# A graph-network kernel: when TensorE sums placed edges, and what ScalarE copies first

## The chip, the cores and the metric

One core of a Trainium2 chip runs the whole program. The metric is the device time of one execution in microseconds (us). The kernel before takes 7880.6 us, the median of 3 runs (7878.4 to 7893.92).

## What is computed

Four graph layers run one after the other over 6250 nodes with 64 features each and 200000 edges (src, dst), which are sorted by dst. Each layer adds its result to x:

```python
h = relu(layernorm(x))
x = x + attention(h)      # score of an edge: exp(clip(k[src] . q[dst])), 4 heads; weighted sums of v[src] by dst
x = x + graph_conv(h)     # xw[src] * norm, summed by dst
x = x + edge_mlp_gru(h)   # relu of two node terms and an edge term, summed by dst, then a gated unit
x = x + light_conv(h)     # h[src] / sqrt(outdeg), summed by dst
```

So every layer gathers a row for each edge by its source and sums rows by destination. The first layer is called the attention layer here; the second and the fourth are the linear layers, since they only sum gathered rows.

## The kernel before

**Tiles and groups.** Nodes lie in 49 tiles of 128, edges in chunks of 128. A step handles one chunk against one tile of destinations; U = 4 steps make a group and R = 4 groups a round. GpSimd (POOL) gathers the 128 rows of each chunk from memory by an indirect DMA (`edge_pool`, L461), 4 for a group. The landed rows of a group have one of R = 4 places in `gat`. A group's gathers wait for three things: the stored table, the place of the group four before (count `used` in the attention layer, `agg` in the linear layers), and the group's indices in `idx`, which ScalarE copies (L487) in `next_indices` for four groups ahead once the rows of the present group have landed.

**The attention layer** has 101 rounds. In one group TensorE (PE) fetches destination rows by one-hot products (`dst_rows`, L783), turns the next group's one-hots (`turn_onehot`, L771; it waits for VectorE's `one_hot` L525 of the same group), and sums the weighted messages of the group before (`sum_messages`, L755). VectorE (DVE) makes the next one-hots (L525), weighs the values (L1545, which frees a place in `gat`), multiplies queries by keys (L1774), adds sums to `acc` (L559), reduces (L1779) and clips (L1782). ScalarE (ACT) copies the turned one-hots (L1134), takes the exponential (L1137) and copies indices.

Beside this, segments of the rounds (`L0_SEGMENTS`) sort 51200 edges (400 chunks) by source tile for the linear layers. In the two segments `PLACE`, 25 rounds each, VectorE's `mark_slots` (L1635, L1636, L1639) makes one-hots of slots at the end of the groups k = 0 and k = 2 of a round, into buffer `b = k // 2`. TensorE's `place_edges` (L1268 to L1273) then sums them into a PSUM bank with 8 matmuls (L1271) that wait for `s_place`, the last of the marks; `mark_slots` waits for `s_placed`, so that its buffer has been read. Behind the second segment `close_window` ends the sum and ScalarE keeps it, and VectorE runs `map_rows`, a chain of small operations, before its next group.

**The linear layers** run 7 turns of 44 groups. The sorted edges need no gather: for a block of two steps `count_blocks` multiplies two one-hots into the PSUM bank `ps[:, 7]` (L640), ScalarE's `take` copies the block (L503) to `blk`, and TensorE multiplies `blk` by rows that lie in SBUF (L606). A group has two such blocks, and 16 of the 44 groups have two more, for which ScalarE also copies tile rows (L516). Between a group's two counts TensorE adds the gathered rows (`add_rows`, L591). ScalarE's order is written out by hand in `take_blocks`: first `next_indices` (it waits for the landing, L475 to L476), then each `take`, which waits for `made`, the count of that block.

Of the kernel before, what the change touches and what calls it, by code (L numbers as in the profile page):

```python
# [76 lines left out]
SG = 4  # L77
# [7 lines left out]
Q0 = [k + sum(MORE_AT[:k]) for k in range(GROUPS + 1)]  # L85
# [30 lines left out]
def build_gnn(nc, x, src, dst, attr, wq, bq, wk, bk, wv, bv, wo, bo, wf, bf, gamma, beta,  # L116
              w_gcn, b_gcn, w1t, b1, w2, b2, wiht, whht, bih, bhh, out):
    with ExitStack() as ctx:
# [351 lines left out]
        def wait_landed(eng, n, r, k):  # L470

            if n in (0, 2):
                eng.wait_ge(L[n]["land"][k], (r + 1) * 16 * U)
            else:
                for half in range(2):  # L475
                    eng.wait_ge(L[n]["land"][2 * k + half], (r + (1 + before_rounds(n))) * (16 * U // 2))  # L476
# [6 lines left out]
        def next_indices(act, n, i, k):  # L483

            wait_landed(act, n, i, k)
            act.wait_ge(s_bcc, NTAB)
            nc.scalar.copy(idx[:, k, :], sidx[:, bass.ds((i * R + k + R) * U, U)]).then_inc(L[n]["idx"], 1)  # L487

        def take_tiles(act, at):

            return nc.values_load_multi_w_load_instructions(  # L491
                offs[0:1, bass.ds(at + NMORE, SG)], engines=(mybir.EngineType.Activation,), min_val=0, max_val=(TILES - 1) * PIECES * D,
                skip_runtime_bounds_check_because="tiles are counted from none to all")[1]

        def take_blocks(act, n):

            s = L[n]
            rows_of, wide = split[n].rearrange("p t c -> p (t c)"), PIECES * D
            act.wait_ge(s_smap, 64 * (n // 2 + 1))

            def take(i, b):
                act.wait_ge(s["made"], i * BPT + (STEP_SLOTS * SG // 2 + b + 1))
                nc.scalar.copy(blk[:, b % 2, :], ps[:, 7, :]).then_inc(s["took"], 1)  # L503

            with act.Fori(0, TURNS) as i:
                d = 0
                for k in range(GROUPS):
                    next_indices(act, n, i * TURN + k // R, k % R)
                    for m in range(SG // 2):
                        take(i, Q0[k] * SG // 2 + m)  # L510
                    if MORE_AT[k]:
                        tiles = take_tiles(act, i * MORE + d * 2)
                        for m in range(SG // 2):
                            act.wait_ge(s["used"], i * (MORE // 2) + d + 1)
                            for e in range(2):
                                nc.scalar.copy(tile_rows[:, d % 2, e * wide:(e + 1) * wide], rows_of[:, bass.ds(tiles[2 * m + e], wide)])  # L516
                            take(i, (Q0[k] + 1) * SG // 2 + m)
                            d += 1
# [555 lines left out]
        def _(act):  # L1074
# [75 lines left out]
            first_indices(act, 1)  # L1150
            split_act(act, 1, y, q)
            take_blocks(act, 1)
            root_of_degrees(slice(2, 3))
            root(0)
# [39 lines left out]
            first_indices(act, 3)  # L1194
            split_act(act, 3, h, h)
            take_blocks(act, 3)


        @block.tensor
        def _(pe):  # L1200
# [62 lines left out]
                nc.tensor.matmul(window, zerob[:, 0:HALF], zero16, start=False, stop=True, skip_group_check=True).then_inc(s_window, 1)  # L1263

            def place_edges(w, i, k):
                if k % 2 == 0:
                    b = k // 2
                    pe.wait_ge(s_place, (i - PLACE[w][0]) * 2 + (w * (WCOLS // CPB) + b + 1))  # L1268
                    for c in range(CPB):
                        for half in range(2):  # L1270
                            mm = nc.tensor.matmul(ps[0:HALF, 7, half * 2 * P:(half + 1) * 2 * P], oh_r[b][:, half * HALF:(half + 1) * HALF, c],  # L1271
                                                  oh_pay[b][:, :, c::CPB], start=False, stop=False, skip_group_check=True)
                    mm.then_inc(s_placed, 1)  # L1273
# [6 lines left out]
            def map_steps(m):  # L1280
# [12 lines left out]
                if not own:  # L1293
                    pe.wait_ge(s_kept, WINDOWS + m + 1)
                    for b in range(NBLK):
# [3 lines left out]
            before_segment = {2: sum_tallies, 3: lambda: open_window(0), 4: lambda: open_window(1), 5: lambda: close_window(1), 7: sum_row_steps,  # L1299
                              8: lambda: map_steps(0), 9: lambda: map_steps(1), 10: lambda: map_steps(2), 11: lambda: map_steps(3), 12: lambda: map_steps(4)}  # L1300
            beside = {3: lambda i, k: place_edges(0, i, k), 4: lambda i, k: place_edges(1, i, k)}
            for segment, (first, end) in enumerate(L0_SEGMENTS):
                if segment in before_segment:
# [625 lines left out]
```

## Time and profile before

| what | value |
|---|---|
| median of 3 runs | 7880.6 us |
| the profiled execution's own time | 7890.17 us |
| its span in the trace | 7888.4 us |
| mean granted TensorE clock | 0.608 of full speed |
| busy: PE, PEld, DVE, ACT, POOL | 81%, 71%, 47%, 29%, 71% |
| attention layer's gathers (L461, `kv_rows`) | 1616, from 141.4 to 2310 us |
| linear layers' gathers (L461, `rows`) | 1232 each, 2451 to 4029 us and 6295 to 7865 us |

The span runs from the first to the last instruction; the execution's own time is 1.8 us longer. Busy shares are means over stages with different limits. PE is the matmul, PEld the weight load beside it. Idle time of an engine is listed with the event that ended it. The gathers of POOL are spans of the issuing instruction; the rows land later.

### The profile page before, as it was taken

To read this page: it belongs to the slowest core of one execution; us is meant where nothing else is said; L and a number is where in the kernel's file an instruction comes from. 1 tells how busy PE (TensorE), PEld (TensorE's weight loads), DVE (VectorE), ACT (ScalarE), POOL (GpSimd) and SP (SyncE) were. 2 spreads that over 40 slices of the span, in tenths; PEclk is the share of its full clock that TensorE was granted. 3 is DMA by queue.
4 is the path that set the end of the run, shared out by engine and by line. 5 is a ranking of instruction groups with operands and counts; after the bars stand their busy time and mean duration, and the time that the engine had idled before them with its cause. 6 is when DMAs were issued, how large, how long until landed. Compare 5 with 4: busy or idle time off the path is not lost.

```text
span 7888.4 us, 193299 instructions
## 1 busy us (share of the span) xinstructions
PE 6376.9 (81%) x51960; PEld 5605.0 (71%) x51961; DVE 3734.2 (47%) x10295; ACT 2322.9 (29%) x6289; POOL 5573.8 (71%) x5731
## 2 busy tenths in 40 slices
PE   6777788888775777777769999999999677777777
PEld 4777788888764555555559999999999555555555
DVE  5567666666655444444443333333333333333333
ACT  2111111111123444444432222222222344444433
POOL 3777777777754777777747777777777177777776
PEclk8555555555556777777765555555555567777776
DMA  2222222222211111111112222222222011111111
GB/s 67 63 64 60 62 60 59 59 60 59 61 54 35 41 41 41 40 41 41 41 34 40 40 39 40 39 39 39 40 39 39 22 40 41 41 41 41 41 41 44
DMA packets 459601, 360.14 MB, mean 46 GB/s; under 512 B 356514, under 2 KB 364969, under 8 KB 457417
## 3 DMA queue, kind: packets, MB, share of 16 engines
q0 software_dynamic: 183104, 282.04, 15.0%
q1 hardware_dynamic: 275945, 70.81, 4.4%
q8 instruction: 338, 5.54, 0.3%
q14 instruction: 214, 1.75, 0.1%
HBM read 340.25 MB, written 39.31 MB: 48 GB/s over the span
## 4 chain that ended last, share of the span: by engine, by line
PE 29%; DMA 18%; issue 17%; POOL 17%; DVE 10%; ACT 4%; ACTq 3%; DVEq 3%; POOLq 0%; SPq 0%
POOL gat L461 17%; DMA gat<-rows,idx 13%; PE ps L640 6%; PE ps L783 5%; DMA gat<-kv_rows,idx 5%; PE ps L591 4%; PE ps L606 4%; PE ps L755 3%; ACT acc L503 3%; PE ps L1271 3%; ACTq L491 2%; PE ps L409 2%; DVE acc L559 1%; DVEq L559 1%; DVE stage L1639 1%
## 5 line engine op out<-in xcount | busy, mean ns | idle before, releaser
L461 POOL DMA_INDIRECT gat<-rows,idx x4080 | 3922.8, 961 | 1632.4 <-issue 1078.1
L461 POOL DMA_INDIRECT gat<-kv_rows,idx x1616 | 1622.5, 1004 | 572.3 <-issue 478.2
L783 PEld LDWEIGHTS ps<-qy,oht 128*128 128x128 f32 x6464 | 1518.9, 331 | 79.5 <-issue 3.4
L755 PE MATMUL ps<-msg,oh 128*128 128x69 f32 (+1 forms) x6480 | 1504.3, 412 | 4.8 <-DVE msg L1545 2.7
L783 PE MATMUL ps<-qy,oht 128*128 x6464 | 1480.4, 410 | 1.8 <-ACT oht L1115 0.9
L755 PEld LDWEIGHTS ps<-msg,oh 128*128 128x128 f32 x6480 | 1471.2, 332 | 5.9 <-DVE msg L1545 2.9
L640 PE MATMUL ps<-acc 128*128 128x256 bf16 x3360 | 1048.8, 403 | 312.6 <-ACT acc L503 195.0
L503 ACT CAST acc<-ps 128x512 bf16<-128x512 f32 x1680 | 979.0, 583 | 1066.6 <-PE ps L640 1066.1
L591 PE MATMUL ps<-gat,oh 128*128 128x64 bf16 x7392 | 460.8, 224 | 567.8 <-DMA gat<-rows,idx 288.7
L688 DVE TENSOR_TENSOR acc<-acc 128x512 bf16<-128x512 bf16 x840 | 357.4, 426 | 1111.1 <-DMA gat<-rows,idx 945.0
L591 PEld LDWEIGHTS ps<-gat,oh 128*128 128x128 bf16 x7392 | 375.8, 125 | 659.0 <-issue 656.5
L606 PEld LDWEIGHTS ps<-acc 128*128 128x128 bf16 x12768 | 691.4, 115 | 201.4 <-issue 7.1
L559 DVE TENSOR_TENSOR acc<-acc,ps 128x69 f32 (+1 forms) x3248 | 693.1, 222 | 120.4 <-issue 6.1
L771 PE MATMUL ps<-identb,oh 128*128 128x128 bf16 x3240 | 503.8, 311 | 286.2 <-DVE oh L525 284.1
L606 PE MATMUL ps<-acc 128*128 (+1 forms) x12768 | 714.3, 217 | 5.3 <-ACT acc L503 5.2
L1859 DVE TENSOR_TENSOR prod<-ps,gat 128x256 f32<-128x256 f32 x404 | 171.6, 425 | 1145.1 <-DMA gat<-rows,idx 1097.8
L771 PEld LDWEIGHTS ps<-identb,oh 128*128 128x128 bf16 x3240 | 375.8, 154 | 338.1 <-DVE oh L525 327.6
L529 DVE TENSOR_TENSOR oh<-iota,dloc 128x512 bf16<-128x512 bf16 x616 | 262.7, 426 | 724.5 <-DMA gat<-rows,idx 715.7
L525 DVE TENSOR_TENSOR oh<-iota,dloc 128x512 f32<-128x512 f32 x810 | 559.6, 691 | 93.8 <-issue 64.9
L1134 ACT COPY oht<-ps 128x512 f32<-128x512 f32 x404 | 236.6, 586 | 1206.3 <-PE ps L771 1206.3
L640 PEld LDWEIGHTS ps<-acc 128*128 128x128 bf16 x3360 | 256.0, 123 | 456.9 <-ACT acc L503 338.8
L690 DVE TENSOR_TENSOR acc<-acc 128x1024 bf16<-128x1024 bf16 x840 | 575.2, 685 | 1.0
(365 smaller groups left out, 5898.6 us busy)
## 6 DMA issues: line engine op xcount, KB each, us to landing
gat<-rows,idx POOLq DMA_INDIRECT x4080
att<-attr_s SPq DMA_DIRECT2D x1620, 16.0 KB
gat<-kv_rows,idx POOLq DMA_INDIRECT x1616, 2.5
attr_s<-in_edge_attr SPq DMA_DIRECT2D x100, 250.0 KB
kv_rows<-stage SPq DMA_DIRECT2D x1, 1792.0 KB, 8.1
kv_rows<-stage SPq DMA_DIRECT2D x1, 1344.0 KB, 6.2
rows<-acc SPq DMA_DIRECT2D x1, 1344.0 KB, 6.3
rows<-qy SPq DMA_DIRECT2D x1, 1344.0 KB, 6.3
```

The source lines that it names most:

```text
L461: nc.gpsimd.indirect_dma_start(to[:, k, u, 0:width], None, table, bass.IndirectOffsetOnAxis(ap=idx[:, k, u:u + 1], axis=0)).then_inc(s["la ...
L503: nc.scalar.copy(blk[:, b % 2, :], ps[:, 7, :]).then_inc(s["took"], 1)
L525: ins = nc.vector.tensor_tensor(oh[:, kk, :, :], iota[:, :].unsqueeze(1).to_broadcast([P, U, P]), dloc[:, bass.ds(at, U)].unsqueeze(2).to_ ...
L559: ins = nc.vector.tensor_tensor(a, a, ps[:, 4 + bank, u * width:(u + 1) * width], ALU.add)
L591: mm = nc.tensor.matmul(to, ohp[:, k, :, u], gatp[:, k, u, m * D:(m + 1) * D], start=False, stop=False, skip_group_check=True)
L606: mm = nc.tensor.matmul(to, blk[:, b % 2, e * SUPER + half * P:e * SUPER + (half + 1) * P], rows_of(m), start=False, stop=False, skip_grou ...
L640: mm = nc.tensor.matmul(ps[:, 7, e * SUPER:(e + 1) * SUPER], ss[:, :, 2 * m + e], sd[:, :, 2 * m + e], start=True, stop=True)
L688: v.tensor_tensor(oh_ss[:, c % STEP_SLOTS, :].rearrange("p (n u) -> p n u", u=SG), iota8[:, 0:P, :], lo_s[:, bass.ds(at, SG)].unsqueeze(1) ...
L690: v.tensor_tensor(oh_sd[:, c % STEP_SLOTS, :].rearrange("p (n u) -> p n u", u=SG), iota8[:, :, :], dl_s[:, bass.ds(at, SG)].unsqueeze(1).t ...
L755: mm = nc.tensor.matmul(ps[:, 4 + k % 2, u * width:(u + 1) * width], oh[:, k, u, :], rhs(u), start=True, stop=True)
L771: mm = nc.tensor.matmul(ps[:, b, u * P:(u + 1) * P], ohv[:, kk, u, :, 1], identb[:, :], start=True, stop=True)
L783: mm = nc.tensor.matmul(ps[:, 2 + b, u * D:(u + 1) * D], oht[:, b, u, :], qf[:, bass.ds(places[u] * D, D)], start=first is None, stop=True ...
```

## The change

Two edits of two lines each; no instruction is added or removed.

```diff
@@ take_blocks (ScalarE, linear layers)
                 for k in range(GROUPS):
+                    take(i, Q0[k] * SG // 2)
                     next_indices(act, n, i * TURN + k // R, k % R)
-                    for m in range(SG // 2):
-                        take(i, Q0[k] * SG // 2 + m)
+                    take(i, Q0[k] * SG // 2 + 1)
                     if MORE_AT[k]:
@@ place_edges (TensorE, attention layer)
             def place_edges(w, i, k):
-                if k % 2 == 0:
+                if k % 2 == 1:
                     b = k // 2
                     pe.wait_ge(s_place, (i - PLACE[w][0]) * 2 + (w * (WCOLS // CPB) + b + 1))
```

TensorE in the attention layer, the first placing segment. Before, the 8 placing matmuls (L1271) stand right behind the message sums (L755) of group k = 0:

```order
L771 MATMUL ps<-identb,oh 128x128 x4
L763 REGISTER_ALU
L755 MATMUL ps<-msg,oh 128x69 x4
L1268 ISA
L1271 MATMUL ps<-stage 124x256 x8
L548 ISA
L548 TENSOR_LOAD tpk
L783 REGISTER_ALU
```

Now the destination rows (L783) of group k = 1 follow the sums of k = 0 directly, of which this is the end, and the placement stands behind the sums of k = 1:

```order
L783 REGISTER_ALU x2
L783 ISA
L783 MATMUL ps<-qy,oht 128x64
L771 MATMUL ps<-identb,oh 128x128 x4
L763 REGISTER_ALU
L755 MATMUL ps<-msg,oh 128x69 x4
L1268 ISA
L1271 MATMUL ps<-stage 124x256 x8
L548 ISA
L548 TENSOR_LOAD tpk
```

The placement moved by one group on PE, behind one more set of L783, L771 and L755; `mark_slots` on VectorE stays in groups k = 0 and k = 2.

ScalarE at the start of a turn of a linear layer (L487 copies indices, L503 takes a block; ISA rows hold waits). Before:

```order
L505 ISA
L487 ISA
L487 COPY idx<-sidx 128x4
L502 ISA
L503 CAST acc<-ps 128x512
L502 REGISTER_ALU
L503 CAST acc<-ps 128x512
```

and now:

```order
L505 ISA
L503 CAST acc<-ps 128x512
L476 ISA
L487 ISA
L487 COPY idx<-sidx 128x4
L502 REGISTER_ALU
L503 CAST acc<-ps 128x512
```

The first block's copy moved ahead of the index copy and of its wait for the landing; the second block's copy stays behind both.

## Rows read from the trace of the kernel before

**Rows 1.** Busy time of each engine in three stretches: ranking, then the two placing segments.

```profile
490.00:855.00 365.00, 266.85 (x1357) 259.93 (x1357) 283.35 (x814) 64.12 (x203) 282.21 (x272) 0.50 0.22 61
889.00:1397.00 508.00, 446.37 (x2214) 429.60 (x2215) 307.71 (x1015) 87.59 (x276) 378.05 (x375) 0.50 0.22 60
1397.00:1990.00 593.00, 518.63 (x2578) 497.76 (x2576) 356.90 (x1187) 102.96 (x323) 434.04 (x428) 0.51 0.21 59
```

Columns: stretch, us, then busy us (and instructions) of PE, PEld, DVE, ACT and POOL, the granted clock, the DMA share, GB/s.

**Rows 2.** Waits, 889 to 1990 us: total us, times, longest us.

```profile
POOL gat L461 <- issue: 236.2, 732, 2.0
POOL gat L461 <- DVE msg L1545: 40.4, 34, 2.5
PE ps L1271 <- DVE stage L1639: 135.1, 100, 2.0
POOL gat L461 <- ACT idx L487: 11.3, 37, 0.3
```

**Rows 3.** Waits of POOL, 2451 to 4029 us, the first linear layer.

```profile
POOL gat L461 <- issue: 341.6, 1121, 0.3
...
POOL gat L461 <- PE ps L591: 21.6, 71, 0.3
POOL gat L461 <- ACT idx L487: 11.9, 39, 0.3
```

**Rows 4.** Timeline, attention layer: start us, us, engine, line, operation, idle before.

```profile
1204.71 0.63 PE L771 MATMUL ps<-identb,oh 128*128 128x128 bf16 x4
...
1205.14 1.92 PE L755 MATMUL ps<-msg,oh 128*128 128x69 f32 x8
...
1206.94 0.67 DVE L1636 TENSOR_TENSOR stage<-stage,h 128x992 f16<-128x992 f16 x1
1206.99 1.43 POOL L461 DMA_INDIRECT gat<-kv_rows,idx  x1 [0.30 <-issue]
...
1208.19 0.68 DVE L525 TENSOR_TENSOR oh<-iota,dloc 128x512 f32<-128x512 f32 x1
1208.33 2.09 PE L1271 MATMUL ps<-stage 128*124 128x256 f16 x8 [1.27 <-DVE stage L1639]
...
1211.82 0.63 PE L771 MATMUL ps<-identb,oh 128*128 128x128 bf16 x4
...
1212.24 1.92 PE L755 MATMUL ps<-msg,oh 128*128 128x69 f32 x8
...
1213.96 1.90 PE L783 MATMUL ps<-qy,oht 128*128 x8
...
1215.66 0.63 PE L771 MATMUL ps<-identb,oh 128*128 128x128 bf16 x4
```

**Rows 5.** Timeline, PE and POOL at two chains of VectorE between segments.

```profile
1998.14 0.61 PE L771 MATMUL ps<-identb,oh 128*128 128x128 bf16 x4 [9.25 <-DVE oh L525]
...
1999.16 0.94 POOL L461 DMA_INDIRECT gat<-kv_rows,idx  x1 [10.51 <-issue]
...
2080.48 0.61 PE L771 MATMUL ps<-identb,oh 128*128 128x128 bf16 x4 [12.13 <-DVE oh L525]
...
2081.49 0.94 POOL L461 DMA_INDIRECT gat<-kv_rows,idx  x1 [0.86 <-issue]
```

**Rows 6.** Timeline, second linear layer, where PE lags furthest behind the landings.

```profile
7657.92 0.20 ACT L487 COPY idx<-sidx 128x4 int32 x1
...
7659.65 0.83 PE L591 MATMUL ps<-gat,oh 128*128 128x64 bf16 x12 [0.30 <-issue]
...
7665.70 0.94 POOL L461 DMA_INDIRECT gat<-rows,idx  x1 [0.30 <-issue]
```

**Rows 7.** Timeline, the last group of the second linear layer.

```profile
7867.07 0.72 PE L591 MATMUL ps<-gat,oh 128*128 128x64 bf16 x12 [0.27 <-DMA gat<-rows,idx]
7867.08 0.58 ACT L503 CAST acc<-ps 128x512 bf16<-128x512 f32 x1
7867.71 0.62 PE L640 MATMUL ps<-acc 128*128 128x256 bf16 x2
```

## The prediction

> **What bounds the kernel now.** I first read the busy time by stretch [rows 1]. In the placing segments PE is busy 446.37 of 508 us (88%) and POOL 378.05 us (74%), so by share alone PE would be the limit. But POOL's gathers never follow each other without a gap. The list of waits in the first linear layer shows it: 341.6 + 21.6 + 11.9 = 375.1 us of idle time ahead of gathers, none over 0.3 us [rows 3]. Over the 1231 gaps between its 1232 gathers that is 0.305 us each: what a gather costs besides its own duration, whoever is named as releaser. In the linear layers POOL waits for nothing else, and its gathers set the pace there.
>
> In the placing segments, 889 to 1990 us, the same sum is 236.2 + 40.4 + 11.3 = 287.9 us, with waits of up to 2.5 us [rows 2], over 375 + 428 = 803 gathers [rows 1]. The fixed gaps explain 803 x 0.305 = 244.7 us. The other 43.2 us are real waits of POOL: here something else sets the pace, and POOL's four places have run empty.
>
> The timeline of two groups says what [rows 4]. From L771 at 1204.71 to L771 at 1211.82 is 7.11 us, a group with a placement; from there to 1215.66 is 3.84 us, one without. A pair takes 10.95 us. POOL's pair, 8 gathers, now takes 8 x (812.09/803 + 287.9/803) = 8 x (1.011 + 0.359) = 10.96 us: POOL is kept at PE's pace. On PE, L1271 stands idle for 1.27 us until the last mark (L1639) is there, and 135.1 us in 100 such waits in all [rows 2].
>
> Last the ends of this stage [rows 5]. At 1999.16 POOL stood 10.51 us: VectorE's chain between two segments held PE's L771 for 9.25 us, and no place was left to gather into. At 2080.48 a longer hold (12.13 us) cost POOL only 0.86 us, that is 0.56 us over the fixed gap, since its places were full by then.
>
> **The change, part by part.**
>
> *The placement one group later.* The 8 matmuls (2.09 us) and their number stay. What goes is the 1.27 us wait: the marks of k = 0 end just before 1208.3, and the placement would now come only behind the sums of k = 1. What is late next is VectorE's one-hot of k = 1 (L525), which still stands behind the marks and ends at 1208.19 + 0.68 = 1208.87 [rows 4]. PE reaches L771 of that group sooner: without a placement L783 starts 1213.96 - 1212.24 = 1.72 us after L755, and L771 1215.66 - 1213.96 = 1.70 us after that, so at 1205.14 + 3.42 = 1208.56. With some 0.06 us for the signal (estimated from such starts in this trace), 0.37 us of wait come back. So PE's pair becomes 10.95 - 1.27 + 0.37 = 10.05 us. The sums L755 then find their messages as now, and the dst rows of k = 2 come 2 us later after the placement, which is within the 10.05.
>
> PE is then faster than POOL. A POOL pair with the fixed gaps alone is 8 x (1.011 + 0.305) = 10.53 us. So POOL sets the pace, its places stay filled, and the gain is 0.43 us per pair, not 0.90: over 803/8 = 100.4 pairs, 43.2 us, the same as the real waits above.
>
> The 1.011 is not fixed. A gather takes 0.94 us alone [rows 5] and 1.43 us beside the marks L1636 to L1639 [rows 4]. How they will meet when POOL leads can't be read from this trace, so I bound it. From above by the ranking stretch, where POOL leads beside heavy VectorE work: 282.21/272 = 1.038 us [rows 1], a pair of 8 x 1.343 = 10.74 us, gain 0.22 x 100.4 = 22 us. From below by the lone gather: 8 x 1.245 = 9.96 us, under PE's 10.05, so PE would bind and the gain be 0.91 x 100.4 = 91 us. I take 1.011, the same marks beside the same gathers. The Trainium skill, on the page "SBUF — State Buffer", section "Who interferes with whom", says that a `tensor_tensor` takes only the read interface shared with GpSimd, while descriptor generation needs the write one (there inferred). By that rule the marks would stretch no gather and the sum would be the one with 91 us; the 1.43 us row disagrees, so the trace decides.
>
> *The hold at 1999 us.* The last placement now comes behind the sums of the last group, so closing the window and VectorE's chain start up to 2.09 us later for PE, and the hold grows from 9.25 to about 11.3 us. That is under the 12.13 us which cost 0.56 us with full places. Gain: 10.51 - 0.30 - 0.56 = 9.65 us. If the places are empty again, nothing is gained here; a loss is bounded by the 2.09 us.
>
> *ScalarE in the linear layers.* The first block is copied without waiting for the landing. That wait was covered: TensorE needs the same landing for L591 between its two counts. In the last group L591 runs from 7867.07 to 7867.79 and the copy L503 from 7867.08 to 7867.66; the second count follows at 7867.71 [rows 7]. So L591 ends it, and nothing is gained even where no POOL work is left to hide it. Bounds at this tail: 0 to 0.2 us per layer, taken as 0.
>
> What pays is the index copy: 0.19 us of work that now waits for this group's first count and a copy of 0.58 us. It feeds POOL four groups ahead. At the deepest lag of PE it is done at 7657.92 + 0.20 = 7658.12, and the gather that uses that place starts at 7665.70, 7.6 us later [rows 6]. In the new order it comes behind the group's first count, which precedes L591 at 7659.65, so it is done by about 7659.65 + 0.58 + 0.19 = 7660.4, with 5.3 us left. POOL also waits for the end of this same L591 (7660.48) anyway. Cost 0. If this cover were gone, every late copy would stop POOL, which is the limit in these layers.
>
> *Sum.* 43.2 + 9.65 + 0 = 52.9 us less. On the profiled execution: 7890.2 - 52.9 = 7837.3. It is 9.6 us above the median of the runs, so for a median: 7880.6 - 52.9 = **7828 us**.
>
> **The rivals.**
>
> *PE paces the placing segments still, at its own new speed.* For it: PE's share of 88%. Also the Trainium skill, on "Perfetto Trace Analysis", section "Identifying the Most-Contended Engine", calls the engine with the highest occupancy the most contended one. Against it: the fixed gap makes POOL full at (1.011 + 0.305) x 8 = 10.53 us a pair, more than PE's 10.05. It needs gathers near 0.94 us. Then 91 + 9.65 = 100 us go: 7780 us.
>
> *Nothing is gained.* The one-hot L525 behind the marks holds L771 for as long as the marks held L1271. For it: both come from the same queue of VectorE. Against it: L525 ends only 0.31 us after PE would reach L771 [rows 4]. It needs a wait of 1.27 us in place of 0.37, and the hold at 1999 us as now: 7881 us.
>
> *Slower: the index copies run POOL dry in the linear layers.* The copy stands behind `made`, so it inherits PE's lag, and ScalarE serves two more copies in 112 groups of each layer. It decides from the point where the copy slips by more than 7.6 us. If then POOL stood in those 224 groups for one block copy and one index copy, 0.77 us, that is 172 us: 7828 + 172 = 8000 us. For it: POOL has no slack at all in these layers [rows 3]. Against it: 5.3 us remain at the deepest lag.
>
> **How the numbers follow.** 0.2% is 15.8 us, about what a measurement of this kernel can tell from no change. Forecast 0.76; PE paces 0.08; nothing gained 0.11, of which I give 0.02 to a small gain over 0.2%; index copies 0.05. So faster 0.86, same 0.09, slower 0.05. The range: upward, gathers of 1.038 us and no gain at the hold give 7880.6 - 22 = 7859, and 5 us for the spread of the runs makes 7864. Downward, half of the stretching gone (0.978 us, a pair of 10.26 us) gives 70 + 9.65 us less, 7801, and 3 us for the runs makes 7798.
>
> **What would show it.** Right: between 889 and 1990 us of the new trace, POOL's idle time is near 0.305 us a gather; L1271 waits for no mark; L771 waits some 0.4 us for L525 once a pair; the gap of 10.51 us is gone or near 1 us; the linear layers take 1578 and 1570 us as before, with no POOL wait over 0.3 us. Wrong: POOL waits over 0.3 us for L487 in the linear layers; L771 waits over 1 us in the placing segments; a mean gather far from 1.011 us there.

## The result and the profile after

The changed kernel takes 7794.45 us, the median of 4 runs (7785.27 to 7798.97); the kernel before, beside it on the same chip, 7879.5 us (7867.43 to 7893.92, 4 runs). The ratio is 0.989, with a 95% interval of 0.9871 to 0.9909. That is 85 us less, where 52.9 were forecast, and just outside the range (its lower end was 7798). The profiled execution took 7794.92 us, with a span of 7793.2 us: 95.3 us under the profiled one of before, which was itself 9.6 us over its median. The traces are read against that 95.3.

First the windows: the two placing segments, which now end near 1892 us, both together with their end, the first linear layer, the edge layer and the second linear layer. Columns as in [rows 1].

```profile
889.00:1397.00 508.00, 446.56 (x2419) 423.59 (x2417) 335.39 (x1118) 96.65 (x304) 386.09 (x401) 0.60 0.24 64
1397.00:1892.00 495.00, 431.38 (x2351) 410.00 (x2350) 324.61 (x1080) 93.46 (x295) 375.90 (x391) 0.60 0.24 65
889.00:1900.00 1011.00, 885.51 (x4802) 840.51 (x4799) 664.56 (x2210) 191.64 (x602) 767.86 (x799) 0.60 0.24 65
2361.50:3936.50 1575.00, 1156.53 (x17051) 906.22 (x17052) 763.26 (x1983) 643.91 (x1586) 1198.99 (x1232) 0.77 0.19 41
4014.00:6032.00 2018.00, 1966.71 (x9290) 1865.23 (x9290) 749.15 (x2418) 506.24 (x1615) 1525.47 (x1616) 0.50 0.23 39
6202.00:7770.00 1568.00, 1127.70 (x15373) 854.38 (x15374) 551.73 (x1145) 640.41 (x1586) 1192.56 (x1232) 0.72 0.19 41
```

Read the last bracket of each row. In the placing segments 792 gathers took 386.09 + 375.90 = 761.99 us of POOL, 0.962 us each; before it was 812.09/803 = 1.011 [rows 1]. The forecast had kept that number. The granted clock rose from 0.50 to 0.60 in the same stretch.

The waits between 889 and 1900 us, as in [rows 2]:

```profile
POOL gat L461 <- issue: 222.4, 730, 0.3
PE ps L771 <- DVE oh L525: 124.4, 100, 3.3
...
POOL gat L461 <- ACT idx L487: 18.6, 61, 0.3
...
POOL gat L461 <- DVE msg L1545: 2.4, 8, 0.3
```

POOL's idle time is 222.4 + 18.6 + 2.4 = 243.4 us over 799 gathers, 0.305 us each, with no wait over 0.3 us: the fixed gap and nothing else. L1271 has no row any more. In its place L771 waits for L525, 100 times and 1.24 us each.

One pair of groups on the timeline, beside [rows 4]:

```profile
1200.25 0.42 DVE L1774 TENSOR_TENSOR prod<-ps,gat 128x256 f32<-128x256 f32 x1 [2.33 <-DMA gat<-kv_rows,idx]
...
1201.57 0.94 POOL L461 DMA_INDIRECT gat<-kv_rows,idx  x1 [0.30 <-issue]
...
1201.81 0.42 DVE L1635 TENSOR_TENSOR stage<-stage,h 128x512 f16<-128x512 f16 x1
...
1202.15 0.67 DVE L1636 TENSOR_TENSOR stage<-stage,h 128x992 f16<-128x992 f16 x1
1202.73 0.75 DVE L1639 TENSOR_TENSOR stage<-stage,h 128x512 f16<-128x512 f16 x2
1202.81 1.15 POOL L461 DMA_INDIRECT gat<-kv_rows,idx  x1 [0.30 <-issue]
1203.40 0.69 DVE L525 TENSOR_TENSOR oh<-iota,dloc 128x512 f32<-128x512 f32 x1
...
1204.15 0.61 PE L771 MATMUL ps<-identb,oh 128*128 128x128 bf16 x4 [0.31 <-DVE oh L525]
...
1206.27 2.02 PE L1271 MATMUL ps<-stage 128*124 128x256 f16 x8
...
1210.56 0.94 POOL L461 DMA_INDIRECT gat<-kv_rows,idx  x1 [0.30 <-issue]
```

L1271 starts without a wait. VectorE now waits for landed rows (2.33 us at L1774), so its marks follow POOL's beat: L1635 starts 0.24 us after a gather. The same four operations lie over the gathers differently: before, L1636 started 0.05 us ahead of a gather, which then took 1.43 us; here L1636 starts well inside a gather of 0.94 us and is over at 1202.82, 0.01 us into the next one, and it is the first L1639 that lies over that start: this gather takes 1.15 us.

And the end of the stage, beside [rows 5]:

```profile
1909.30 0.61 PE L771 MATMUL ps<-identb,oh 128*128 128x128 bf16 x4 [9.28 <-DVE oh L525]
...
1910.32 0.94 POOL L461 DMA_INDIRECT gat<-kv_rows,idx  x1 [1.53 <-issue]
```

**Where the 95.3 us went.** From first to last gather the attention layer took 2168.6 us and takes 2077.9, 90.7 less. In that, idle time of POOL above its fixed gap fell from 54.1 to 1.8 us (52.3 less), and the gathers themselves from 1622.5 to 1584.1 us (38.4 less). The linear layers are 3.4 and 3.0 us shorter, the edge layer 0.3 us longer, and the first gather starts 1.4 us later. So the forecast's 52.9 us of waits came as forecast; the miss is the 38.4 us by which the gathers got shorter. (Between the two medians, 85 us apart, 32 us are left to explain; the two traces differ by 10 us more.)

**What lies over a gather's start.** For 800 gathers, those issued while the placing segments run, I took the VectorE operation that had started last before it and was still running 0.1 us into it, and summed how much longer than 0.944 us these gathers took (us, with the number of gathers; operations that cross under 12 starts are left out). The last two columns are experiments told of below, in which a line is named by its number in the changed kernel:

```
crosses the start of a gather   before        changed      marks later   marks shifted
L1636, one-hot of slots         31.8 (85)     5.5 (69)     -             3.9 (61)
L525, destination one-hots      20.6 (138)    3.9 (129)    4.7 (48)      3.1 (22)
L1639, payload                   1.9 (12)     2.4 (22)     0.5 (95)      18.5 (32)
L1635, one-hot of places         -            -            4.8 (26)      -
L1545, weighed values            0.4 (21)     3.6 (41)     3.3 (80)      3.6 (76)
L559, L1774, reduces             0.0 (205)    0.0 (218)    0.0 (188)     0.0 (183)
nothing                         -0.2 (330)    0.0 (311)   -0.1 (351)    -0.2 (417)
all 800                         55.0          16.6         13.8          29.7
```

The first five read both inputs from SBUF; L559 and L1774 read one of them from PSUM, and a reduce (L1779) has one input. Only the former lengthen a gather, and only when they started before it. The size follows one rule: the end of the operation, less the start of the gather, less 0.12 us. L1636 of before ends at 1206.94 + 0.67 = 1207.61, less 1206.99 and 0.12 is 0.50, and the gather took 1.43 - 0.94 = 0.49 us more [rows 4]. Summed over before, the rule gives 32.3 us for L1636 where 31.8 were measured, and 21.7 for L525 where 20.6 were.

For some cells of the table the sum is off: 7.1 us for L1545 in the changed kernel where 3.6 were measured, 8.0 for L1639 in the last column where 18.5 were. Row by row the traces show why. First, an operation must have started some hundredths of a us ahead. Those of L1545 that started less than 0.025 us before the gather (9 of 41) lengthened nothing; for the other 32 the rule gives 4.1 us. Second, some gathers wait for the next such operation too. All 32 in the last column last until the second L1639 ends, less 0.12 us, which makes 18.7 us. Over the twelve kernels traced here, 7978 gathers were crossed by an operation with two SBUF inputs (L525, L1545, the marks, and the one-hots of the linear layers) that had started at least 0.05 us ahead and for which the rule gives 0.05 us or more. 7867 of them took the rule's time to within 0.025 us, and the other 111 waited for the end of the next operation. Why these 111 did so stays open.

### The profile page after: what moved, and what is told of

The parts are those of the page before. It is cut to its first block, busy times and chain, and to the rows that moved or that the text cites. A ratio compares the mean times of both kernels' runs of the same rounds, so it can differ in the third digit from the quotient of the medians.

```text
span 7793.2 us, 193295 instructions
## 1 busy us (share of the span) xinstructions
PE 6258.6 (80%) x51956; PEld 5497.2 (71%) x51961; DVE 3731.5 (48%) x10295; ACT 2338.6 (30%) x6289; POOL 5529.6 (71%) x5731
## 4 chain that ended last, share of the span: by engine, by line
DMA 26%; PE 21%; issue 18%; POOL 14%; DVE 10%; ACT 4%; DVEq 3%; ACTq 3%; POOLq 0%; SPq 0%
DMA gat<-rows,idx 16%; POOL gat L461 14%; DMA gat<-kv_rows,idx 10%; PE ps L640 6%; PE ps L591 5%; PE ps L606 3%; ACT acc L503 3%; ACTq L491 2%; DVE acc L559 2%; PE ps L409 2%; DVEq L559 2%; PE ps L755 1%; DVE prod L1859 1%; PE ps L783 1%; DVE oh L525 1%
## 5 line engine op out<-in xcount | busy, mean ns | idle before, releaser
L461 POOL DMA_INDIRECT gat<-kv_rows,idx x1616 | 1584.1, 980 | 520.7 <-issue 452.7
L783 PEld LDWEIGHTS ps<-qy,oht 128*128 128x128 f32 x6464 | 1484.4, 322 | 86.7 <-issue 3.3
L755 PE MATMUL ps<-msg,oh 128*128 128x69 f32 (+1 forms) x6480 | 1463.2, 403 | 4.8 <-DVE msg L1545 2.8
L783 PE MATMUL ps<-qy,oht 128*128 x6464 | 1449.6, 402 | 2.0 <-issue 1.1
L755 PEld LDWEIGHTS ps<-msg,oh 128*128 128x128 f32 x6480 | 1425.8, 322 | 8.2 <-DVE msg L1545 2.9
L503 ACT CAST acc<-ps 128x512 bf16<-128x512 f32 x1680 | 982.6, 585 | 1486.2 <-PE ps L640 1486.2
L771 PE MATMUL ps<-identb,oh 128*128 128x128 bf16 x3240 | 488.7, 304 | 412.9 <-DVE oh L525 406.3
L559 DVE TENSOR_TENSOR acc<-acc,ps 128x69 f32 (+1 forms) x3248 | 691.9, 221 | 121.0 <-issue 6.4
L771 PEld LDWEIGHTS ps<-identb,oh 128*128 128x128 bf16 x3240 | 343.1, 145 | 480.3 <-DVE oh L525 463.6
L525 DVE TENSOR_TENSOR oh<-iota,dloc 128x512 f32<-128x512 f32 x810 | 558.1, 689 | 93.8 <-issue 65.3
L690 DVE TENSOR_TENSOR acc<-acc 128x1024 bf16<-128x1024 bf16 x840 | 575.0, 685 | 1.0
```

The lines of the kernel that those rows point to most:

```text
L461: nc.gpsimd.indirect_dma_start(to[:, k, u, 0:width], None, table, bass.IndirectOffsetOnAxis(ap=idx[:, k, u:u + 1], axis=0)).then_inc(s["la ...
L525: ins = nc.vector.tensor_tensor(oh[:, kk, :, :], iota[:, :].unsqueeze(1).to_broadcast([P, U, P]), dloc[:, bass.ds(at, U)].unsqueeze(2).to_ ...
L559: ins = nc.vector.tensor_tensor(a, a, ps[:, 4 + bank, u * width:(u + 1) * width], ALU.add)
L690: v.tensor_tensor(oh_sd[:, c % STEP_SLOTS, :].rearrange("p (n u) -> p n u", u=SG), iota8[:, :, :], dl_s[:, bass.ds(at, SG)].unsqueeze(1).t ...
L755: mm = nc.tensor.matmul(ps[:, 4 + k % 2, u * width:(u + 1) * width], oh[:, k, u, :], rhs(u), start=True, stop=True)
L771: mm = nc.tensor.matmul(ps[:, b, u * P:(u + 1) * P], ohv[:, kk, u, :, 1], identb[:, :], start=True, stop=True)
```

## The experiments

Two theories at the start. **The placement carries it all**: the 85 us come from edit one, 52 as waits and 38 as a better meeting of marks and gathers. **ScalarE's part**: part of the unforecast gain is edit two. Each kernel below states its ratio to the kernel before, run on the same chip.

**e1_place_only**: the kernel before with the placement edit alone.

```diff
-                if k % 2 == 0:
+                if k % 2 == 1:
```

> The kernel before with the placement in the odd groups alone; ScalarE's order is the old one. Theory A (the placement carries the whole gain, part by the waits of POOL that go, part by shorter gathers): the attention layer ends some 90 us earlier, POOL's mean gather in the placing segments is near 0.965 us, and the time is 80 to 90 us under the kernel before. Theory B (ScalarE's edit has a share of its own, the 3 us that each linear layer's gathers are shorter by): 75 to 82 us under it, with linear layers as before (1577 and 1571 us of gathers).

Measured: 7803.6 us against 7889.14, ratio 0.9887 (0.9872 to 0.9902). Its placing windows:

```profile
889.00:1397.00 508.00, 445.65 (x2399) 423.14 (x2400) 334.39 (x1113) 95.79 (x301) 386.02 (x401) 0.59 0.25 64
1397.00:1892.00 495.00, 435.60 (x2364) 414.53 (x2364) 323.85 (x1078) 93.44 (x295) 375.95 (x391) 0.59 0.25 65
```

POOL's 792 gathers take 761.97 us here, 761.99 in the changed kernel. The placement carries the whole gain.

**e2_scalar_only**: the kernel before with ScalarE's new order alone.

```diff
+                    take(i, Q0[k] * SG // 2)
                     next_indices(act, n, i * TURN + k // R, k % R)
-                    for m in range(SG // 2):
-                        take(i, Q0[k] * SG // 2 + m)
+                    take(i, Q0[k] * SG // 2 + 1)
```

> The kernel before with ScalarE's new order in the linear layers alone. Theory A: no change, within 4 us; POOL has no wait over 0.3 us in the linear layers. Theory B: 4 to 8 us faster, gathers of the linear layers shorter by some 3 us each. Rival (indices come late): slower, with waits of POOL for L487.

Measured: 7888.68 us against 7889.14, ratio 0.9999 (0.999 to 1.0008). This edit does nothing to the time. Its first linear layer took 1581.5 us against 1577.5, its second 1570.5 against 1570.6: the few us that the linear layers of these traces differ by are no effect of the order. (The changed kernel traced a second time, e10_changed_again, had 1576.6 and 1563.8 us where the first trace had 1574.1 and 1567.6.)

**e8_indices_last**: the changed kernel with the index copy behind all block copies of its group. It asks how much room edit two left.

```diff
-                    next_indices(act, n, i * TURN + k // R, k % R)
                     take(i, Q0[k] * SG // 2 + 1)
                     if MORE_AT[k]:
...
+                    next_indices(act, n, i * TURN + k // R, k % R)
```

> The changed kernel, with ScalarE's index copy of the linear layers moved behind all block copies of its group, the extra blocks' too. My account of the index copies (POOL needs them 6 us or more after they are made, so they cost nothing there): within 6 us of the changed kernel, no wait of POOL over 0.3 us in the linear layers. Rival (the copies were near their limit, and the change lives on a thin margin): POOL waits for L487 in the groups with extra blocks, and the time rises by 10 us or more.

Measured: 7804.08 us against 7897.65, ratio 0.9883 (0.9866 to 0.9899), the changed kernel's. POOL's waits in its first linear layer:

```profile
POOL gat L461 <- issue: 342.6, 1124, 0.3
POOL gat L461 <- ACT idx L487: 30.8, 101, 0.3
```

None is over 0.3 us: 373.4 us over 1225 waits is again the fixed gap. The second linear layer has no longer wait either, although the smallest lead of an index copy over its gather is down to 2.2 us there (copy at 6673.09, gather at 6675.51). In the changed kernel it is 6.01 us:

```profile
7560.39 0.20 ACT L487 COPY idx<-sidx 128x4 int32 x1
...
7566.60 0.94 POOL L461 DMA_INDIRECT gat<-rows,idx  x1 [0.30 <-issue]
```

**e3_marks_later**: the changed kernel, with the marks of a group made in the next group, behind L1545. It moves the marks to another place between the gathers and leaves everything else.

```diff
                         weigh_values(g, (k - 1) % R)
+                        if segment in marks and k % 2 == 1:
+                            mark_slots(marks[segment], i, k - 1)
```

(with the call at the group's end taken out by an emptied entry of `beside`.)

> The changed kernel, with the marks of groups k = 0 and 2 made in the next group, behind its one-hot (L525) and its weighing (L1545). The mark's first operation would then start 0.2 to 0.6 us into a gather, about where it does now (0.3 to 0.5). Phase theory (a gather is stretched by where in it the marks fall): mean gather in the placing segments 0.96 to 0.98 us, time within 10 us of the changed kernel; PE's wait for L525 ahead of L771 in these groups falls from 1.24 us to under 1 us, which brings nothing, since POOL sets the pace. Rival (PE at 10.05 us a pair is what paces the segments now): 10 us or more faster than the changed kernel.

Measured: 7801.28 us (7792.05 to 7804.95) against 7889.14, ratio 0.9888 (0.9873 to 0.9903). PE gets its marks later and its clock is lower, 0.57, with no effect:

```profile
889.00:1397.00 508.00, 456.44 (x2418) 432.09 (x2418) 333.90 (x1124) 96.68 (x304) 385.32 (x403) 0.57 0.25 65
1397.00:1892.00 495.00, 444.82 (x2358) 420.90 (x2357) 319.90 (x1079) 92.96 (x294) 375.83 (x392) 0.57 0.25 65
```

The marks start 0.0 to 0.2 us (72 of 100) or 1.2 us (26) after a gather, not 0.2 to 0.6 as expected, and the mean gather is 761.15/795 = 0.957 us. A second good place, then, not the same one. PE's wait for L525 fell to 97.9/104 = 0.94 us, under the 1 us expected, and brought nothing.

**e4_marks_shifted**: the same with one reduce of 0.41 us, whose result nothing reads, ahead of the marks.

```diff
                         if segment in marks and k % 2 == 1:
+                            v.tensor_reduce(pause[:, :], prod[:, 1 - b, :].rearrange("p (a d) -> p a d", d=DH), AX.X, ALU.add)
                             mark_slots(marks[segment], i, k - 1)
```

> As the kernel with later marks, with one reduce of VectorE (0.41 us, its result is used by nothing) ahead of each set of marks, so that they start 0.6 to 1.0 us into a gather. Phase theory: the gathers beside marks stretch by 0.25 to 0.5 us as in the kernel before, the mean gather rises to 0.98 to 1.01 us, and the time is 10 to 35 us above the kernel with later marks. Rival (the stretch follows the amount of VectorE work and who leads, not the place of the marks): within 5 us of it, mean gather as there.

Measured: 7813.81 us (7808.3 to 7820.67) against 7889.14, ratio 0.9902 (0.9887 to 0.9917): 12.5 us over e3_marks_later, and the runs of the two do not overlap. The windows over the same 1003 us:

```profile
889.00:1397.00 508.00, 483.48 (x2391) 459.72 (x2392) 343.41 (x1147) 94.78 (x298) 387.51 (x396) 0.51 0.24 64
1397.00:1892.00 495.00, 466.37 (x2317) 441.78 (x2316) 331.97 (x1119) 92.26 (x291) 377.52 (x386) 0.52 0.24 64
```

782 gathers instead of 795, at 765.03/782 = 0.978 us. The size is within the 10 to 35 us expected, but not by the expected place: the marks start 0.3 to 0.5 us after a gather, not 0.6 to 1.0. The table above says what decides: not the start of the chain, but which of its operations lies over the next gather's start, here L1639 in 32 cases for 18.5 us. Of these, 8.0 come by the rule and the rest because the gathers waited for the second L1639 too, and L1636's 3.9 are 0.1 by the rule. Without this unexplained part the gathers of the two kernels would differ by some 2 us, not 16: the price of a crossing follows from the rule alone in most places, but not in this kernel. That the clock went back to 0.51 while PE was busy 94.7% of these windows (949.85 of 1003 us) cost nothing that POOL's gaps show.

**e5_two_inputs, e6_one_input, e7_copies**: the changed kernel with three operations added to the end of each group of the edge layer, where no gather was stretched. Two SBUF inputs, one input to a reduce, and a copy, on memory that nothing uses there. The theory was that only the first kind stretches gathers.

```diff
                     accumulate(dve, 2, g, k, 2, places, D)
+                    for m in range(3 * k, 3 * k + 3):
+                        v.tensor_tensor(stage[:, 1, m * 256:(m + 1) * 256], zeros[:, 0:256], zeros[:, 0:256], ALU.add)
```

> The changed kernel, with three VectorE additions more at the end of each group of the third layer (the edge network), each with both inputs in SBUF (256 float32 elements, some 0.4 us each, results used by nothing). In that layer no gather of POOL is stretched now (mean 0.944 us), although VectorE makes one-hots there. Theory P (a gather is locked out by a VectorE operation that reads two tensors from SBUF, until that operation ends, and ends 0.49 us later): gathers there stretch to up to 1.4 us where an addition runs 0.5 us into them, the mean rises over 0.96 us. Rival (only the scaled products and marks do it, or their place beside TensorE's work): the mean stays at 0.944.

> As the kernel with two-input additions, with three reduces in their place (one input in SBUF, 256 float32 elements, about the same 0.4 us each). Theory P: no gather of the third layer is stretched, mean 0.944 us, although VectorE is as busy. Rival (any VectorE work at that point of a gather stretches it): the mean rises as with the additions.

> As the kernel with two-input additions, with three float32 copies of 256 elements from SBUF to SBUF in their place. By the Trainium skill's page on SBUF such a copy takes both shared interfaces, so gathers of the third layer stretch where one runs (mean over 0.95 us); by theory P in its narrow form (only two-input operations) the mean stays at 0.944.

Measured, one run each: 7970.99, 7941.05 and 7835.57 us; on the same chip the kernel before took 7897.65 and e8_indices_last 7804.08. The edge layer of each, in this order, one row of each kernel's windows:

```profile
4022.00:6209.00 2187.00, 2010.83 (x9288) 1864.38 (x9288) 1138.41 (x3627) 505.46 (x1614) 1693.44 (x1616) 0.50 0.22 36
```

```profile
4017.00:6191.00 2174.00, 2011.00 (x9287) 1864.22 (x9287) 1127.14 (x3627) 505.34 (x1614) 1680.50 (x1616) 0.50 0.22 37
```

```profile
4021.00:6073.00 2052.00, 2009.51 (x9287) 1864.57 (x9288) 1000.14 (x3627) 505.42 (x1614) 1558.96 (x1616) 0.50 0.23 39
```

The gathers take 1.048, 1.040 and 0.965 us against 1525.47/1616 = 0.944 in the changed kernel. The theory falls as it was put: the reduces cost nearly as much as the additions of two inputs. The timeline of e5_two_inputs shows why:

```profile
4500.90 0.94 POOL L461 DMA_INDIRECT gat<-rows,idx  x1 [0.30 <-ACT idx L487]
4500.97 1.09 DVE L1863 TENSOR_TENSOR stage<-zeros 128x256 f32<-128x256 f32 x3
4501.97 0.68 DVE L525 TENSOR_TENSOR oh<-iota,dloc 128x512 f32<-128x512 f32 x1
4502.15 1.32 POOL L461 DMA_INDIRECT gat<-rows,idx  x1 [0.30 <-issue]
```

The added operations (L1863) started behind the gather and left it at 0.94 us. What they did was to push L525 to 0.18 us ahead of the next gather: 4501.97 + 0.68 - 4502.15 - 0.12 = 0.38 us by the rule, and 0.38 measured. In the changed kernel the same L525 starts 0.08 us behind a gather and costs nothing:

```profile
4501.06 0.94 POOL L461 DMA_INDIRECT gat<-rows,idx  x1 [0.30 <-ACT idx L487]
```

```profile
4501.14 0.69 DVE L525 TENSOR_TENSOR oh<-iota,dloc 128x512 f32<-128x512 f32 x1
```

Over the layer, the gathers whose start L525 crosses took 167.9, 155.7 and 33.9 us too long (398, 400 and 347 of them), and the layer grew by 168.4, 155.5 and 33.9 us over its 2017.2 us of before. Nearly the whole price is L525's.

Only 4, 6 and 6 of the added operations lay over a gather's start themselves, but these few rows keep the three kinds apart. An addition, of which the third ends at 4626.12 + 1.09 = 4627.21, 0.25 us by the rule:

```profile
4626.12 1.09 DVE L1863 TENSOR_TENSOR stage<-zeros 128x256 f32<-128x256 f32 x3
...
4626.84 1.19 POOL L461 DMA_INDIRECT gat<-rows,idx  x1 [0.30 <-issue]
```

A reduce, of which the third ends at 6188.52 + 1.06 = 6189.58, 0.14 us by the rule if it held for reduces:

```profile
6188.52 1.06 DVE L1863 TENSOR_REDUCE stage<-zeros 128x4 f32<-128x256 f32 x3
...
6189.32 0.94 POOL L461 DMA_INDIRECT gat<-rows,idx  x1 [0.30 <-issue]
```

A copy, of which the third ends at 4029.89 + 0.89 = 4030.78, 0.09 us by the rule:

```profile
4029.89 0.89 DVE L1863 COPY stage<-zeros 128x256 f32<-128x256 f32 x3
...
4030.57 1.03 POOL L461 DMA_INDIRECT gat<-rows,idx  x1 [0.30 <-issue]
```

Among those that started 0.04 us or more ahead of the gather, the three additions cost 0.13, 0.24 and 0.15 us, where the rule gives 0.14, 0.25 and 0.16. The three reduces cost 0.00 each, and the one copy 0.09. So the theory holds for an operation that lies over a start; with a single row, the copy is a hint and no more.

The whole times differ by 30 us between the first two kernels, their edge layers by 13. Of the rest, 11 us lie between the edge layer's last gather and the next layer's first, where POOL has nothing to do: 170.7 us at a granted clock of 0.50 in e5_two_inputs, 159.3 us at 0.56 in e6_one_input.

**e9_pause**: an attempt to use the rule. The changed kernel with a reduce of 0.25 us ahead of the second pair of one-hots in the linear layers' groups, meant to let a gather start first.

```diff
                 if MORE_AT[k]:
+                    nc.vector.tensor_reduce(sc[:, k % 2, k // 2 % 2, 0:1], prod[:, 0, 0:96], AX.X, ALU.add)
                     step_one_hots(dve, n, i, Q0[k] + 1, i * MORE + (NOWN + d * SG))
...
                 if n == 1 and EXTRA_AT[k]:
+                    nc.vector.tensor_reduce(sc[:, k % 2, k // 2 % 2, 1:2], prod[:, 0, 0:96], AX.X, ALU.add)
```

> The changed kernel, with one short reduce of VectorE (one input, some 0.2 us, result unused) ahead of the second pair of step one-hots (L688, L690) and ahead of the second pair of source one-hots (L538, L539) in the linear layers. Crossing theory (a gather is stretched only by a VectorE operation with two SBUF inputs that started before it and still runs 0.12 us into it; the stretch is what is left of that operation then): the second L688 starts now 0.05 to 0.2 us ahead of a gather and would start behind its beginning, so 15 to 28 us of stretch go in the two linear layers and the time falls by 12 to 28 us against the changed kernel. Rival (the stretch follows the amount of two-input work): no change, or a few us slower.

Measured: 7858.98 us (11 runs, 7843.35 to 7866.79) against 7872.85, ratio 0.9977 (0.9968 to 0.9986). That is 71 us slower than the changed kernel beside it, not 12 to 28 faster. Linear, edge and linear layer:

```profile
2361.50:3972.00 1610.50, 1166.94 (x17060) 918.59 (x17061) 800.65 (x2207) 645.28 (x1587) 1235.26 (x1232) 0.75 0.16 40
4051.00:6102.00 2051.00, 1985.66 (x9288) 1864.32 (x9289) 751.22 (x2418) 505.56 (x1614) 1558.08 (x1616) 0.50 0.20 39
6267.00:7835.00 1568.00, 1131.60 (x15379) 856.73 (x15380) 569.30 (x1257) 640.75 (x1586) 1191.60 (x1232) 0.72 0.17 41
```

The first linear layer grew by 36 us, all in its gathers (1235.26 against 1198.99 us): the second L690 and L538, which the reduce was meant to help, now cross starts for 21.1 and 14.4 us. The second linear layer stayed. The edge layer, in whose code nothing changed, grew by 33 us. Its timeline is the clearest picture of the mechanism:

```profile
4503.20 0.69 DVE L525 TENSOR_TENSOR oh<-iota,dloc 128x512 f32<-128x512 f32 x1
...
4508.82 0.69 DVE L525 TENSOR_TENSOR oh<-iota,dloc 128x512 f32<-128x512 f32 x1
```

```profile
4503.27 1.43 POOL L461 DMA_INDIRECT gat<-rows,idx  x1 [0.30 <-ACT idx L487]
...
4508.75 0.94 POOL L461 DMA_INDIRECT gat<-rows,idx  x1 [0.30 <-ACT idx L487]
```

L525 starts 0.07 us ahead of one gather and 0.07 us behind the next group's: 1.43 us against 0.94. It crossed 112 starts there for 33.2 us. What shifted the beat in a layer that was not edited stays open.

**e10_changed_again**: the changed kernel beside e9_pause, for its spread.

> The changed kernel once more, on the same chip, for the comparison with the kernel with pauses: 1.0% to 1.2% under the kernel before.

Measured: 7788.03 us (7778.96 to 7797.95) against 7872.85, ratio 0.9888 (0.9873 to 0.9903). Its 789 gathers of the placing windows took 762.86 us, 0.967 each.

No version beat the changed kernel.

## Why the prediction missed

*What bounds the kernel.* Right. The fixed gap of 0.305 us a gather is there in every stretch, and POOL is the limit once PE no longer is.

*Real waits of POOL, 43.2 us, and the hold, 9.65 us.* Right, 52.9 together; 52.3 were measured over the layer. POOL waits for the fixed gap alone. The hold on PE did not grow to 11.3 us: it is 9.28, as before. POOL's gap there went from 10.51 to 1.53 us: 8.98 gained where 9.65 were forecast, since 1.23 us over the fixed gap are left and not 0.56.

*The mean gather, kept at 1.011 us.* **This step failed.** "The same marks beside the same gathers" took the stretch as a property of the marks. It is one of their meeting: 0.962 us was measured, and (1.011 - 0.962) x 800 = 39 us is the miss. e3_marks_later and e4_marks_shifted show it by themselves: the same marks, moved by a reduce of 0.41 us, cost 12.5 us. So does the table, gather by gather. The bound from below in the text (0.944 us) held; the range's end at half the stretch (0.978 us) did not. The forecast had the row that told the mechanism, L1636 at 1206.94 and the gather at 1206.99 [rows 4], and read from it only that marks stretch gathers.

*The new wait of PE, 0.37 us a pair.* Mis-sized, at 1.24 us, and listed as a sign of the forecast being wrong. It costs nothing, since POOL leads: PE arrives early and waits. The 0.37 held for a PE that leads; a waiting engine's wait grows by its lead. Part of the lead came with the clock. The groups of PE's instructions between 889 and 1892 us of the changed kernel, with busy us and mean ns of one:

```profile
L755 PE MATMUL ps<-msg,oh 128*128 128x69 f32 x1592 | 340.0, 383 | 0.0
L783 PE MATMUL ps<-qy,oht 128*128 x1587 | 334.4, 378 | 0.4 <-issue 0.4
```

Before, between 889 and 1990 us, the same two had a mean of 418 and 412 ns, at a granted clock of 0.50 instead of 0.60. PE's busy time is 877.94/99 = 8.87 us a pair (792 gathers, 8 a pair) where it was 965.00/100.4 = 9.61 [rows 1]. So PE's own pair, at this clock, is some 0.7 us under the 10.05 us which the prediction took for it. POOL takes 8 x (0.962 + 0.305) = 10.14 us a pair, and PE waits 1.24 us in each: the rival *PE paces* did not occur. Its 7780 us lies nearer to the measured time than the forecast, but for a reason that was not at work.

*The Trainium skill's rule.* On the page "SBUF — State Buffer", section "Who interferes with whom", a `tensor_tensor` is said not to hold up descriptor generation. Here the rows speak for the page's other two sentences on this pair: an operation of VectorE with two SBUF inputs contends with GpSimd's reads of SBUF, and the order of issue decides who blocks. 1.43 us with L525 0.07 us ahead and 0.94 us with it 0.07 us behind (e9_pause) agree with that. The rows show a hold on one side only: of before's L525, the 561 that started inside a gather took 0.691 us on average, and the 249 others 0.691 too. That ports are what is held no run shows.

*ScalarE, cost 0.* Right: ratio 0.9999 alone. The lead of the index copy is 6.01 us at the least, against 5.3 forecast. The rival *index copies run POOL dry* is dead with room to spare, since 2.2 us of lead were still enough.

*Nothing gained.* Did not occur: L525 holds L771 for 1.24 us, as this rival asked for, but in the placing segments POOL was never held up by it.

## What to carry to other kernels

When an engine stops being paced by another, its operations meet its neighbours' at new offsets, and a mean that holds for one beat must not be carried into the other: ask which operation will lie over the start of which gather, and keep both ends of that in the range. Here an operation of VectorE with two SBUF inputs costs a gather nothing if it starts just behind it, and nearly its whole remaining length if it starts just ahead; a pause of 0.25 us put in without knowing the resulting beat cost 71 us. A wait that appears on an engine off the critical path is its slack, and tells of no cost.

## What was not expected of the hardware

- The stretch of an indirect gather depends on the order of two starts. Over the twelve traces, gathers took 0.49 us longer on average where L525 had started 0.05 to 0.15 us before them (964 cases), and 0.00 us where it started 0 to 0.15 us after them (2315 cases).
- Operations that read PSUM (L559, L1774) or are reduces (L1779) crossed 205 gathers' starts in the placing rounds of before, and cost 0.0 us.
- The granted clock in the placing segments went from 0.50 to 0.60, though PE's busy share stayed at 88% (877.94 of 1003 us after, 965.00 of 1101 before). With the reduce of e4_marks_shifted the share was 94.7% and the clock 0.51. The profiled executions of e10_changed_again and of the changed kernel had a mean granted clock of 0.673 and 0.622 over the span and took 7797.95 and 7794.92 us: the clock moved, and the time of the layers, which POOL sets, did not. Between the edge layer and the second linear layer it does count: 170.6 us from last to first gather in the changed kernel at a clock of 0.50, 159.1 us in e3_marks_later at 0.56.
- An edit in the linear layers lengthened the unchanged edge layer between them by 33 us (e9_pause), through the same crossing of starts.
